# Eight-core transformer kernel: the high part of the next layer's rows moved to GpSimd, with new instruction orders and a changed last round

## The edit

On GpSimd a new function `later_rows_high` makes xs_hi of every unit but the first two (u >= TPB), in place of ScalarE's `split_later_rows`; GpSimd's `split_later_rows`, which makes xs_lo, stays and stands later in the round. TensorE gets `late_spin`: products of the identity with itself into the bank p_f or p_k, whose results nobody reads, in rounds 25 and 26, after the last rotation has been made. `finish` of the last four units moves from a lag of 7 rounds (TensorE) and 77 rounds (VectorE) to a lag of 4 on both, so that it stands in rounds 24 to 27. The orders of TensorE, VectorE, ScalarE and GpSimd within a round are changed.

```diff
--- before.py
+++ after.py
@@ -322,6 +322,11 @@
                 for _ in range(times):
                     mm(bank[:, 0:128], rows, rows, start=True, stop=True)
 
+            def late_spin(times):
+
+                wait(pe, W.rot_k, 2 * CLOCKS)
+                spin(p_k, ident[:], times)
+
             pe.wait_ge(W.pool_zero, 1)
             spin(ps[3], hid[:, 0, :], SPIN[0])
             pe.wait_ge(W.id_load, 16)
@@ -550,7 +555,7 @@
 
             spin(p_f, ident[:], 14)
             first_rows(1)
-            for i in range(UNITS + 7):
+            for i in range(UNITS + 4):
                 if i == 2:
                     spin(p_f, ident[:], 8)
                 for u in at(i, 2):
@@ -568,54 +573,63 @@
                     project_high(CPU * u, 2)
                 for u in at(i, 0):
                     project_low(CPU * u, 1)
-                for u in at(i, 1):
-                    project_low(CPU * u, 2)
                 if i == 1:
                     spin(p_f, ident[:], 5)
                 for u in at(i, 1):
                     transposes(CPU * u, 1)
+                for u in at(i, 0):
+                    project_high(CPU * u, 0)
+                for u in at(i, 1):
                     transposes(CPU * u, 0)
-                for u in at(i, 0):
-                    project_high(CPU * u, 0)
+                    project_low(CPU * u, 2)
+                for u in at(i, 0):
                     project_low(CPU * u, 0)
+                for u in last_units(i, 4):
+                    finish(u)
                 for u in at(i, 2):
                     attend(CPU * u)
                 for u in at(i, 1):
                     mask(CPU * u)
                     scores(CPU * u)
+                if i == 25:
+                    late_spin(11)
                 for u in at(i, 2):
                     probs_transposed(CPU * u + 1)
-                for u in at(i, 1):
-                    transposes(CPU * u + 1, 1)
                 if i == 0:
                     spin(p_f, ident[:], 5)
                 for u in at(i, 0):
                     project_high(CPU * u + 1, 1)
                     project_low(CPU * u + 1, 1)
                 for u in at(i, 1):
+                    transposes(CPU * u + 1, 1)
+                if i == 26:
+                    late_spin(9)
+                for u in at(i, 3):
+                    rows_back(u)
+                for u in at(i, 0):
+                    project_high(CPU * u + 1, 0)
+                    project_low(CPU * u + 1, 0)
+                for u in at(i, 1):
                     project_high(CPU * u + 1, 2)
                     project_low(CPU * u + 1, 2)
-                for u in at(i, 0):
-                    project_high(CPU * u + 1, 0)
-                for u in last_units(i, 7):
-                    finish(u)
-                for u in at(i, 3):
-                    rows_back(u)
-                for u in at(i, 0):
-                    project_low(CPU * u + 1, 0)
+                if i == 25:
+                    late_spin(3)
                 for u in at(i, 2):
                     attend(CPU * u + 1)
-                for u in at(i, 1):
-                    transposes(CPU * u + 1, 0)
+                    out_projection(u, 0)
+                if i == 26:
+                    late_spin(2)
                 for u in at(i, 3):
                     hidden(u, 0)
                     hidden(u, 1)
-                for u in at(i, 2):
-                    out_projection(u, 0)
+                for u in at(i, 1):
+                    transposes(CPU * u + 1, 0)
                 for u in at(i, 3):
                     hidden(u, 2)
                 for u in at(i, 2):
                     out_projection(u, 1)
+                if i == 26:
+                    late_spin(2)
                 for u in at(i, 3):
                     ffn_out(u, 0)
                     ffn_out(u, 1)
@@ -883,17 +897,17 @@
                 v.tensor_tensor(x_tok[:, k, :], x_tok[:, k, :], p_q[:, 128 * k:128 * k + 128], ALU.add
                                 ).then_inc(W.fin_add, 1)
 
-            for i in range(UNITS + 77):
+            for i in range(UNITS + 4):
                 for u in at(i, 2):
                     softmax_inverse(CPU * u)
                 for u in at(i, 1):
-                    root(u, 1, 3)
-                    rotate_sin(CPU * u + 1, 1)
-                    root(u, 3, 5)
+                    root(u, 1, 2)
+                    rotate_cos(CPU * u + 1, 1)
+                    root(u, 2, 6)
                 for u in at(i, 4):
                     gate(u, 0)
                 for u in at(i, 1):
-                    root(u, 5, 6)
+                    root(u, 7, 8)
                 for u in at(i, 4):
                     gate(u, 1)
                 for u in at(i, 1):
@@ -901,63 +915,59 @@
                 for u in at(i, 4):
                     gate(u, 2)
                 for u in at(i, 1):
-                    root(u, 7, 8)
+                    root(u, 8, 9)
+                for u in at(i, 3):
+                    add_attention(u, 0)
+                for u in at(i, 1):
+                    root(u, 9, STEPS)
                 for u in at(i, 3):
                     add_attention(u, 1)
-                    add_attention(u, 0)
-                for u in at(i, 1):
-                    root(u, 8, STEPS)
                 for u in at(i, 4):
                     add_ffn(u, 1)
                     add_ffn(u, 0)
                 for u in at(i, 1):
+                    rotate_sin(CPU * u + 1, 0)
                     rotate_cos(CPU * u + 1, 0)
                 for u in at(i, 3):
                     variance(u)
                 for u in at(i, 2):
                     softmax_top(CPU * u + 1)
+                for u in at(i, 3):
+                    row_root(u, 1, 2)
+                for u in at(i, 2):
                     softmax_centre(CPU * u + 1)
                 for u in at(i, 3):
-                    row_root(u, 1, 2)
-                for u in at(i, 1):
-                    rotate_sin(CPU * u + 1, 0)
-                for u in at(i, 3):
-                    row_root(u, 2, 3)
+                    row_root(u, 2, 5)
                 for u in at(i, 2):
                     softmax_total(CPU * u + 1)
                 for u in at(i, 0):
+                    rotate_cos(CPU * u, 1)
+                for u in at(i, 2):
+                    softmax_inverse(CPU * u + 1)
+                for u in at(i, 3):
+                    row_root(u, 5, 6)
+                for u in at(i, 0):
+                    rotate_sin(CPU * u, 1)
+                for u in at(i, 3):
+                    row_root(u, 6, ROW_STEPS + 1)
+                for u in at(i, 0):
                     norms(CPU * u, 1)
-                for u in at(i, 3):
-                    row_root(u, 3, 4)
-                for u in at(i, 2):
-                    softmax_inverse(CPU * u + 1)
-                for u in at(i, 3):
-                    row_root(u, 4, 5)
-                for u in last_units(i, 77):
+                    rotate_cos(CPU * u, 0)
+                for u in at(i, 1):
+                    softmax_top(CPU * u)
+                for u in at(i, 0):
+                    rotate_sin(CPU * u, 0)
+                for u in at(i, 1):
+                    softmax_centre(CPU * u)
+                for u in at(i, 3):
+                    normalise(u)
+                for u in at(i, 0):
+                    norms(CPU * u, 0)
+                for u in last_units(i, 4):
                     finish(u)
                 for u in at(i, 0):
-                    rotate_sin(CPU * u, 1)
-                for u in at(i, 3):
-                    row_root(u, 5, 6)
-                for u in at(i, 0):
-                    rotate_cos(CPU * u, 1)
-                for u in at(i, 3):
-                    row_root(u, 6, ROW_STEPS + 1)
-                for u in at(i, 0):
-                    rotate_cos(CPU * u, 0)
-                for u in at(i, 1):
-                    softmax_top(CPU * u)
-                for u in at(i, 0):
-                    rotate_sin(CPU * u, 0)
-                    norms(CPU * u, 0)
-                for u in at(i, 1):
-                    softmax_centre(CPU * u)
-                for u in at(i, 0):
-                    rotate_cos(CPU * u + 1, 1)
                     norms(CPU * u + 1, 1)
-                for u in at(i, 3):
-                    normalise(u)
-                for u in at(i, 0):
+                    rotate_sin(CPU * u + 1, 1)
                     norms(CPU * u + 1, 0)
                 for u in at(i, 1):
                     softmax_total(CPU * u)
@@ -1120,11 +1130,6 @@
                   bias=vecs[0:w, u // NT, V_GATE + c:V_GATE + c + 1]).then_inc(gelu_done[c], 1)
 
 
-            def split_later_rows(u):
-
-                if u >= TPB:
-                    split_rows(u)
-
             def split_next_weights(u, k):
 
                 for c in next_chunks(u)[k:k + 1]:
@@ -1135,20 +1140,21 @@
                 for u in at(i, 1):
                     square(CPU * u + 1, 1)
```

(51 more changed lines are left out.)

## The computation

```python
x = x + _L0_attn_ref(_layernorm(x), w_q, b_q, w_k, b_k)       # causal, one head of 16
y = _layernorm(x)
for i in range(6):                                             # DEPTH
    # attention: 16 heads of 64, windows of 32 that see themselves and the window before
    qkv = y @ Wqkv[i]                                          # 128 -> 3 * 1024
    q, k = l2norm(q) * qs[i], l2norm(k) * ks[i]
    q, k = rotary(q) * scale, rotary(k) / scale
    p = softmax(mask(8 * q @ k.T))
    y = (p @ v) @ Wo[i] + y
    # feed-forward
    n = (y - mean) / sqrt(var + 1e-5) * g[i] + b[i]
    a, gate = split(n @ W1[i] + b1[i])                         # 128 -> 2 * 341
    y = (a * gelu(gate)) @ W2[i] + b2[i] + y
return x + y
```

## Baseline

| | us |
|---|---|
| median of 3 runs | 457.58 (457.48 to 457.60) |
| the profiled execution's own time | 457.59 |
| its span, slowest core | 455.7 |
| busy: TensorE, VectorE | 432.2, 402.2 |
| busy: ScalarE, GpSimd | 392.3, 337.0 |

### Profiler output for the unedited kernel

The page is one execution under the profiler, slowest core; times in us unless marked ns, Lnnn a source line. Parts: engine busy times, 40 slices in busy tenths (PEclk is TensorE's granted clock), DMA queues, the critical chain, the costliest instruction groups (busy, mean ns, idle before and its releaser), DMA issues.

```text
span 455.7 us, 14968 instructions; the slowest of 8 cores (454.8 to 455.7 us)
## 1 busy us (share of the span) xinstructions
PE 432.2 (95%) x5290; PEld 376.3 (83%) x5290; DVE 402.2 (88%) x1150; ACT 392.3 (86%) x775; POOL 337.0 (74%) x321
## 2 busy tenths in 40 slices
PE   8889899999999999999999999999999999999765
PEld 7777788898898889889889888888988988887664
DVE  3778899999999999999999999999999999997532
ACT  3534789999999999999999999999999999998741
POOL 5456899887779987889978889886898886865100
PEclk9999999999999999999999999999999999999976
DMA  6851112117103117103125103143110510110000
GB/s 151 210 129 40 31 49 58 56 43 193 40 26 98 33 38 195 50 4 105 47 59 152 49 20 88 48 100 112 48 30 9 140 37 2 48 36 26 26 0 24
DMA packets 23685, 30.24 MB, mean 66 GB/s; under 512 B 2238, under 2 KB 12476, under 8 KB 23612
## 3 DMA queue, kind: packets, MB, share of 16 engines
q1 hardware_dynamic: 22812, 27.71, 23.3%
q10 hardware_dynamic: 800, 1.57, 1.2%
HBM read 18.00 MB, written 0.26 MB: 40 GB/s over the span
## 4 chain that ended last, share of the span: by engine, by line
PE 36%; ACT 34%; issue 19%; DVE 7%; POOL 1%; DMA 1%; ACTq 0%; POOLq 0%; DVEq 0%
ACT qbd L974 7%; PE bank L485 5%; ACT pt L974 5%; ACT L1087 5%; PE bank L519 5%; PE bank L443 4%; PE bank L473 4%; ACT squares L1053 3%; PE bank L455 3%; PE bank L418 3%; ACT k_t L974 2%; PE bank L396 2%; PE bank L403 2%; PE bank L397 2%; PE bank L531 2%
## 5 line engine op out<-in xcount | busy, mean ns | idle before, releaser
L1236 POOL TENSOR_TENSOR rotated<-rotated,turned 128x512 f32<-128x512 f32 x96 | 122.7, 1286 | 14.4 <-DVE turned L746 14.4
L1250 POOL TENSOR_TENSOR rotated<-rotated,root_y 128x512 f32<-128x512 f32 x96 | 100.0, 1047 | 23.5 <-DVE root_y L788 23.3
L1240 POOL TENSOR_TENSOR probs<-probs,total 128x512 f32<-128x512 f32 x48 | 50.2, 1045 | 38.2 <-DVE total L844 38.2
L734 DVE TENSOR_TENSOR rotated<-bank,tab 128x512 f32<-128x512 f32 x96 | 65.4, 682 | 2.1 <-ACT squares L1053 1.8
L753 DVE TENSOR_REDUCE ssq<-squares 128x8 f32<-128x512 f32 x96 | 65.2, 680 | 2.1 <-ACT squares L1053 2.0
L974 ACT ACTIVATE pt<-bank 64x512 f32<-64x512 f32 x96 | 57.0, 594 | 10.7 <-PE bank L455 8.8
L746 DVE TENSOR_TENSOR turned<-bank,tab 128x512 f32<-128x512 f32 x96 | 65.7, 684 | 0.3 <-issue 0.3
L396 PE MATMUL bank<-w_lo,xs_hi 128*128 128x512 f32 x144 | 63.6, 442 | 1.7 <-DVE rotated L734 0.9
L473 PEld LDWEIGHTS bank<-pt,vring 128*64 128x64 f32 x1536 | 51.7, 139 | 15.8 <-issue 13.7
L1053 ACT ACTIVATE squares<-bank 128x512 f32<-128x512 f32 x96 | 57.3, 597 | 8.2 <-PE bank L403 7.1
L443 PEld LDWEIGHTS bank<-k_t,qbd 128*64 128x64 f32 x1536 | 50.8, 138 | 10.8 <-ACT qbd L974 10.7
(11 more groups left out here) (123 smaller groups left out, 885.3 us busy)
## 6 DMA issues: line engine op xcount, KB each, us to landing
vring<-vring SPq DMA_DIRECT2D x48, 192.0 KB, 2.4
raw<-in_wqkv SPq DMA_DIRECT2D x10, 768.0 KB, 6.8
wo<-in_wo SPq DMA_DIRECT2D x6, 512.0 KB, 11.0
w<-in_w SPq DMA_DIRECT2D x6, 341.0 KB
raw<-in_wqkv ACTq DMA_DIRECT2D x2, 768.0 KB, 9.6
vring<-vring SPq DMA_DIRECT2D x24, 64.0 KB, 2.1
qks<-in_qks SPq DMA_DIRECT2D x6, 128.0 KB, 6.3
w<-in_w SPq DMA_DIRECT2D x6, 128.0 KB
```

The lines of the kernel that those rows point to most:

```text
L734: v.tensor_tensor(rotated[:, n % RING_V, s, :].rearrange("p (h d) -> p h d", h=HPC), src, cos, ALU.mult).then_inc((W.rot_q, W.rot_k)[s], 1)
L1236: gp.tensor_tensor(x, x, turned[:, n % 2, s, :], ALU.add).then_inc((W.add_q, W.add_k)[s], 1)
L1250: gp.tensor_tensor(x, x, root_y[:, u % 2, first:first + HPC].unsqueeze(2).to_broadcast([128, HPC, DH]), ALU.mult).then_inc((W.norm_q, W.no ...
```

## Forecast, written ahead of the run

TensorE was taken to set the steady rounds, with about nothing gained there. At the end, 1.8 us from the clock and 2.2 from closings make 4.0, plus 0.5 from shorter last rounds: 453.0 us, range 449.5 to 457.5.

## On the chip

Faster: a run takes 1.8% less time than it did.

The changed kernel takes 449.37 us (449.24 to 449.50, 4 runs) against 457.53 us of the kernel before: a ratio of 0.9821, with a 95% interval of 0.9808 to 0.9834, or 8.2 us less. In some executions the cores of one die show a lower granted clock than the others and the time is up to 11% longer; such executions are left out of every time given here.

The account below looks back on a forecast made before the run.

Parts of the forecast that it names:

- the right two causes at the end: Last rounds and closings: spins holding TensorE's clock, 1.8 us, and three closings made in earlier rounds, 2.2 us; together 4.0.
- ScalarE isn't the last one ready, so its relief is worth about nothing: Steady rounds: 22 conversions of 0.307 us leave ScalarE, 6.8 us, but it isn't last ready, so about nothing gained.
- The doubt of 2 to 3 us: Steady rounds: uncertainty either way around the gain of about nothing from ScalarE's relief and the new orders.
- the new orders would give about nothing: Steady rounds: the new orders, together with ScalarE's relief, gain about nothing, with 2 to 3 us of doubt either way.
- The clock gives back 1.8 us: Last rounds: spins hold TensorE's clock, shortening attend group, hidden products and transpositions by 2.3 us if throughout; 1.8 counted.
- the half of the gap that I held back: TensorE's 3.00 us idle before a transposition: spins take 1.5 us, half stays idle, so 1.8 counted instead of 2.3.
- The closings save 2.2 us: Behind the last round: with three closings made earlier, the last starts near 450.4 instead of 452.61, saving 2.2 us.
- 0.5 us more from shorter last rounds with less on ScalarE: Last rounds: an estimated 0.5 us saved as they shorten with less work on ScalarE, added to the 4.0.
- Slower if GpSimd stands still for X: Steady rounds: GpSimd's copy waits for X, TensorE waits 0.4 us in 22 rounds, 8.8 us added: 462 us; chance 0.14.

## Review

### Why the prediction fell short

It named a faster kernel and the right two causes at the end, and was wrong in the size: 4.5 us forecast, 8.2 us measured, 449.37 us against a forecast of 453.0 and a lower bound of 449.5.

**The main cause.** The 8.2 us have three parts, each shown by a run. First, taking the conversion of 0.307 us per round off ScalarE: between VectorE's addition that makes X of unit 0 and that of unit 20, twenty steady rounds, the old kernel with that alone went from 329.64 to 326.89 us, 2.8 us less and the same as the changed kernel's 326.87. Second, the late spins, idle products in the last rounds that keep TensorE's granted clock up, save 3.2 us: the changed kernel without them took 452.57 us. Third, closing three of the last four units inside the rounds saves 2.0 us: with the four in a row behind the last round again it took 451.32 us. Together 8.0. The new orders save nothing on top: the old orders with the other three things took 449.44 us. The first part is taken from the steady rounds; by whole times it was 2.4 us when added alone to the old kernel, whose closings then ran at a lower clock, and 1.9 us when taken out of the changed one, where the new orders win 0.8 us back.

**"ScalarE isn't the last one ready, so its relief is worth about nothing": this step failed.** It was read from shares of busy time, 59.5 of 60 us on TensorE and 58.5 on ScalarE. But TensorE's full row went with waits inside the rounds. In 300 us its score products waited 8.8 us for ScalarE's copies of the queries, and 5.3 us with the conversion moved to GpSimd and nothing else changed; these waits show mostly on its weight loads, while its matmuls, pipelined with modelled ends, look busy. The chain that ended last, in the profile before, gave ScalarE 34% and issue 19% beside TensorE's 36%; with the conversion alone moved it became 66% for TensorE and 14% for ScalarE. The doubt of 2 to 3 us that the forecast set beside this term does cover the 2.8 us; the value in the sum, nothing, does not. That the new orders would give about nothing was right.

The Trainium skill, Perfetto Trace Analysis, Identifying the Most-Contended Engine, says that matmul busy time is not a good measure of how close TensorE is to its limit and that the FLOPs achieved and the share of weight loading are to be taken instead, with plain occupancy for ScalarE and VectorE. The traces here agree in part. Before, weight loading is 260.7 of 300 us and ScalarE 290.9, and relief of ScalarE paid. But in the changed kernel the same rows give 259.5 for weight loading, 288.1 for ScalarE and 293.9 for VectorE, and added TensorE work still cost more than half of its own length.

**Why not more.** Twenty conversions are 6.1 us of ScalarE, and 2.8 us came back in the twenty rounds. What stops the gain is shown only in part. One more identity product ahead of each attend group, some 10 us of work, made the twenty rounds 5.5 us longer, with TensorE then busy for 300.0 of 300 us and 90% of the chain on it. So TensorE has some 4.4 us of room left in twenty rounds, and behind that it sets the pace.

**"The clock gives back 1.8 us": right in mechanism, too small.** 3.2 us came. Two things were missed. The spins were priced at 1.5 us for eleven, each at an eighth of a group of eight instructions; but a float32 product of this size is two instructions, eleven took 2.72 us, and so they filled nearly all of the idle 3.0 us, and no clock was lost for the half of the gap that I held back: this stretch gave 2.5 us (from X of unit 21 to X of unit 22, 15.79 us without the spins and 13.33 with them). And the sum stopped at the groups around 430 to 437 us. The last unit's hidden products and feed-forward output, 2.93 and 1.53 us before and 1.60 and 1.04 after, ran in a second low stretch, which the trace before already showed. Holding the clock there too gave 0.8 us more (from X of unit 22 to X of unit 23, 7.97 and 7.17 us).

**"The closings save 2.2 us": right**, 2.0 us measured. The three that moved cost 0.5 us in the last rounds, which was not in the sum, and saved 2.6 behind them.

**"0.5 us more from shorter last rounds with less on ScalarE": not borne out.** From X of unit 20 to X of unit 23 the old kernel took 37.89 us, and 37.74 us with the conversion alone moved.

**"Slower if GpSimd stands still for X": half of it took place.** GpSimd does stand still ahead of the new copy, 12.5 us in 8 rounds, up to 1.8 us at a time. But the trace shows no engine that waits for the copy in turn, and it took 0.291 us, less than the 0.458 us that was taken as its bound.

### What to carry to other kernels

When three engines are all busy for 96% and more, read the chain that ended last and the waits of the fullest engine's weight loads before the shares: here an engine with a third of the chain paid when relieved, though another showed a fuller row. Do not expect all of the time taken off to come back, here 2.8 of 6.1 us. At the end of a kernel look for every group of matmuls that takes twice its earlier time, not only the first, and fill the whole idle gap ahead of it with idle products, sized by the time of such products in a row.

### What the runs showed of the hardware

A float32 product of 128 rows and 128 columns is two matmul instructions and takes 0.25 us in a row of eleven at the full clock; set singly ahead of attend groups it cost 0.138 us, and the idle of about 0.37 us that 37 of these groups' weight loads had before (13.6 us in sum) was gone. A copy with conversion of 128 x 128 took 0.291 us on GpSimd and 0.307 us on ScalarE. After an idle gap of 3.00 us in the kernel before, and of 2.60 us in the one without spins, the granted clock stood at 0.50 in the four microseconds from 432; with the gap filled it was 1.00 there.
